# Attention scores in column-tiled products, and P and h turned without DMA transposes

**Profile.** How to read it: one execution, slowest core, us unless ns; L and a number is a source line. 1 busy time by engine, 2 the same in 40 slices (tenths; PEclk the granted TensorE clock), 3 DMA queues, 4 the chain that set the end, 5 groups by cost and what they waited for, 6 DMA issues and landing times.

```text
span 1501.9 us, 21375 instructions; the slowest of 8 cores (1493.3 to 1502.0 us)
## 1 busy us (share of the span) xinstructions
PE 1417.1 (94%) x8720; PEld 668.3 (44%) x8720; DVE 763.9 (51%) x1476; ACT 486.0 (32%) x825; POOL 149.1 (10%) x185
## 2 busy tenths in 40 slices
PE   5999999999999999999999999999999979987784
PEld 2444444444444444444444444444444447752221
DVE  2344334534543543543445344345445537789987
ACT  3331022122122122122122212222212137888997
POOL 0000000000000000000000000000001022201554
PEclk9999999999999999999999999999999989986777
DMA  8984004646362753476345474446324276612447
GB/s 272 319 252 124 0 17 73 96 71 91 72 122 46 113 91 65 88 109 90 71 91 94 62 120 89 64 85 116 60 56 97 53 223 226 197 51 78 163 164 257
DMA packets 224450, 170.11 MB, mean 113 GB/s; under 512 B 175296, under 2 KB 191824, under 8 KB 223328
## 3 DMA queue, kind: packets, MB, share of 16 engines
q1 hardware_dynamic: 217008, 135.90, 38.2%
q0 software_dynamic: 6912, 32.30, 11.4%
q10 hardware_dynamic: 432, 0.54, 0.1%
HBM read 118.62 MB, written 41.94 MB: 107 GB/s over the span
## 4 chain that ended last, share of the span: by engine, by line
PE 83%; ACT 7%; DMA 5%; DVE 3%; issue 2%; SPq 1%; DVEq 0%; ACTq 0%
PE ps L393 29%; PE ps L407 28%; PE ps L382 7%; PE ps L369 7%; PE ps L441 3%; ACT arenaA L691 3%; PE ps L322 2%; PE ps L460 2%; DMA arenaA<-arenaA 2%; PE ps L528 1%; PE ps L420 1%; DMA vw<-wqt 1%; DMA vw<-wkt 1%; ACT arenaA L704 1%; DMA vw<-wo 1%
## 5 line engine op out<-in xcount | busy, mean ns | idle before, releaser
L407 PE MATMUL ps<-vw,arenaA 128*128 128x512 bf16 x2048 | 452.7, 379 | 4.1 <-DMA arenaA<-arenaA 2.4
L393 PE MATMUL ps<-xT,arenaA 128*128 128x512 bf16 x2048 | 452.5, 379 | 0.8 <-ACT arenaA L633 0.8
L407 PEld LDWEIGHTS ps<-vw,arenaA 128*128 128x128 bf16 x2048 | 200.2, 98 | 246.3 <-DMA arenaA<-arenaA 3.4
L819 DVE TENSOR_REDUCE small<-ps 128x1 f32<-128x512 f32 x256 | 175.0, 684 | 253.4 <-PE ps L393 249.7
L633 ACT ACTIVATE arenaA<-ps,small 128x1024 bf16<-128x1024 f32 x128 | 141.5, 1110 | 497.2 <-DVE small L832 497.2
L393 PEld LDWEIGHTS ps<-xT,arenaA 128*128 128x128 bf16 x2048 | 198.2, 98 | 233.0 <-ACT arenaA L633 1.1
L853 DVE SCALAR_TENSOR_TENSOR arenaA<-ps,small,arenaA 128x1024 f32<-128x1024 f32 x32 | 41.1, 1284 | 151.1 <-PE ps L407 151.1
L382 PE MATMUL ps<-xT,arenaA 128*128 128x512 bf16 x512 | 111.8, 379 | 0.0
L691 ACT ACTIVATE arenaA<-ps 128x1024 bf16<-128x1024 f32 x107 | 107.7, 1054 | 10.8 <-PE ps L528 10.3
L369 PE MATMUL ps<-arenaA,xT 128*128 128x512 bf16 x512 | 110.8, 379 | 0.0
L626 ACT ACTIVATE arenaA<-ps,ubias 128x512 bf16<-128x512 f32 x64 | 44.0, 688 | 163.1 <-PE ps L382 163.1
(11 more groups left out here) (101 smaller groups left out, 1004.0 us busy)
## 6 DMA issues: line engine op xcount, KB each, us to landing
vw<-xt SPq DMA_DIRECT2D x32, 512.0 KB, 10.1
arenaA<-x SPq DMA_DIRECT2D x32, 512.0 KB, 8.3
y<-arenaA SPq DMA_DIRECT2D x33, 256.0 KB, 3.1
f1b<-f POOLq DMA_DIRECT2D x32, 256.0 KB, 6.9
hsp<-arenaA POOLq DMA_DIRECT2D x32, 256.0 KB, 4.6
f2b<-f POOLq DMA_DIRECT2D x32, 256.0 KB, 7.3
arenaA<-f1b SPq DMA_DIRECT2D x32, 256.0 KB, 3.6
vw<-f2b SPq DMA_DIRECT2D x8, 1024.0 KB, 6.2
```

Source lines behind the costliest of these rows:

```text
L393: mm = e.matmul(bank(kb), A[:, QP + c * 512 + (i % 4) * 128:QP + c * 512 + (i % 4 + 1) * 128], B[:, c * S + h * 2048 + kb * 512:c * S + h ...
L407: mm = e.matmul(bank(bk), A[:, PT + (n % 2) * 2048 + kt * 128:PT + (n % 2) * 2048 + (kt + 1) * 128], V[:, (h * 16 + kt) * 1024 + v * 512:( ...
L819: e.reduce_max(sm(n // 2, kb), bank(kb), AX.X)._wait_ge(t_sc, 4 * n + kb + 1).then_inc(v_mx, 1)
```

**Starting point.**

| what | value |
|---|---|
| median of 3 runs | 1505.99 us (1502.02 to 1669.03) |
| the profiled execution | 1503.55 us, span of its slowest core 1501.9 us |
| TensorE busy | 1417.1 us, 94% of the span |
| VectorE busy | 763.9 us, 51% |
| ScalarE busy | 486.0 us, 32% |
| hardware DMA queue q1 | 217008 packets, 135.90 MB, 38.2% of 16 engines |
| two thirds of the span, the slices of the attention loop | TensorE 9 tenths or more in every one, granted clock 9 tenths or more |

**Computes.**

```
# x: (8, 4096, 1024); one batch element per core
qkv = x @ W_qkv + b_qkv;  q, k, v = split(qkv)
attn = softmax(q @ k.T / 32)                    # 4096 x 4096 for each element
x = layernorm(x + (attn @ v) @ W_out + b_out)   # this is h
grouped = x.reshape(-1, 16, 1024)               # 16 neighbouring tokens
logits = einsum('btd,des->btes', grouped, controller) + tie
perm = (logits == logits.max(over t))           # one token of 16 for each expert
sel = einsum('btd,btes->besd', grouped, perm)
inner = relu(einsum('besd,desf->besf', sel, f1) + bias)
inter = einsum('besf,esfd->besd', inner, f2)
x = layernorm(x + einsum('besd,btes->btd', inter, perm))
```

**Patch.** P is no longer turned by DMA. The 32 x 32 block transpose of VectorE turns only within blocks, so the scores are laid out to suit it: each product now takes 32 queries as weights (group g), against one quarter (a) of the keys in alternate runs of 32, and writes partitions 32a to 32a + 31 of bank g. One 128 x 512 bank then holds 32 queries, with the keys spread over partitions and columns. Scores of a half tile are 128 products of 32 weight columns in place of 32 of 128 columns; the same 2048 keys stream past each 32 queries. The context product is as before.

The maximum of a query is now spread over four groups of partitions, and so is its sum; small copies between partitions, a reduction and copies back gather them. The exponentials go bank by bank (4 of 512 columns in place of 2 of 1024). For h, VectorE turns blocks and 16 small DMA copies bring them to their partitions; the last two tiles are turned by TensorE and copied by ScalarE. The first part of product1(1) stands a little earlier at the end of the loop.

```diff
         def scores(n):
             i, h = n // 2, n % 2
-            for kb in range(4):
+            for g in range(4):
                 for c in range(NC):
-                    w = ready(*(taken(kb) if c == 0 else []), *([(c_q, n + c + 1)] if n % 8 == kb == 0 else []))
-                    mm = e.matmul(bank(kb), A[:, QP + c * 512 + (i % 4) * 128:QP + c * 512 + (i % 4 + 1) * 128],
-                                  B[:, c * S + h * 2048 + kb * 512:c * S + h * 2048 + (kb + 1) * 512], start=c == 0, stop=c == NC - 1)
-                    mm._maybe_wait_ge(w)
+                    w = ready(*(taken(g) if c == 0 else []), *([(c_q, n + c + 1)] if n % 8 == g == 0 else []))
+                    q0 = QP + c * 512 + (i % 4) * 128 + g * 32
+                    for a in range(4):
+                        mm = e.matmul(bank(g)[quad(a), :].rearrange("p (k j) -> p k j", j=32), A[:, q0:q0 + 32], keys_of(c, h, a),
+                                      start=c == 0, stop=c == NC - 1, tile_position=(0, 32 * a))
+                        mm._maybe_wait_ge(w if a == 0 else None)
                 mm.then_inc(t_sc, 1)
-                free[kb] = (c_ex, 2 * n + kb // 2 + 1)
+                free[g] = (c_ex, 4 * n + g + 1)
...
+    def keys_of(c, h, a):
+        return B[:, c * S + h * 2048:c * S + (h + 1) * 2048].rearrange("p (k a j) -> p a k j", a=4, j=32)[:, a]
...
         def exponent(n):
             i, h = n // 2, n % 2
-            for p in range(2):
-                w = ready(*([pt_at(n - 1, p)] if n >= 1 else []), (v_hb, 3 * n + 3))
-                a = e.activation(A[:, P + p * 1024:P + (p + 1) * 1024], PS[:, p * 1024:(p + 1) * 1024], AF.Exp, bias=sm(i, 8), scale=SCALE,
-                                 accum_out=sm(i, 10 + 2 * h + p))
+            for g in range(4):
+                w = ready(*([(v_pt, 2 * (n - 1) + g // 2 + 1)] if n >= 1 else []), (v_hb, 8 * n + 8))
+                a = e.activation(A[:, P + g * 512:P + (g + 1) * 512], bank(g), AF.Exp, bias=score_bias(n)[:, g:g + 1], scale=SCALE,
+                                 accum_out=part_sum(i)[:, h * 4 + g:h * 4 + g + 1])
                 a._maybe_wait_ge(w).then_inc(c_ex, 1)
...
         def half_bias(n):
             i, h = n // 2, n % 2
-            w = ready(*([(c_ex, 2 * n)] if n else []), (v_mx, 4 * n + 4))
-            e.reduce_max(sm(i, 4), sm(i, 0, 4), AX.X)._maybe_wait_ge(w).then_inc(v_hb, 1)
-            w = ready((v_c, i + 1), (v_hb, 3 * n + 1))
-            e.tensor_tensor(sm(i, 6 + h), sm(i, 4), sm(i, 5), ALU.add)._maybe_wait_ge(w).then_inc(v_hb, 1)
-            e.tensor_scalar(sm(i, 8), sm(i, 6 + h), sm(i, 5), -SCALE, ALU.subtract, ALU.mult)._wait_ge(v_hb, 3 * n + 2).then_inc(v_hb, 1)
+            for a in range(1, 4):
+                w = ready((v_mx, 4 * n + 4))
+                c = e.tensor_copy(part_max(n)[0:32, 4 * a:4 * a + 4], part_max(n)[quad(a), 0:4])
+                c._maybe_wait_ge(w).then_inc(v_hb, 1)
+            parts = part_max(n)[0:32].rearrange("p (a g) -> p g a", a=4)
+            m = group_max(i)[:, 4 * h:4 * h + 4]
+            e.reduce_max(m, parts, AX.X)._wait_ge(v_hb, 8 * n + 3).then_inc(v_hb, 1)
+            for a in range(4):
+                w = ready(*([(c_ex, 4 * (n - 1))] if n >= 2 else []), (v_hb, 8 * n + 4))
+                c = e.tensor_scalar(score_bias(n)[quad(a), :], m, -SCALE, None, ALU.mult)
+                c._maybe_wait_ge(w).then_inc(v_hb, 1)
+
+        def turn(n):
+            src = A[:, P:P + 2048].rearrange("p (g k j) -> p g k j", g=4, j=32)
+            dst = turned(n).rearrange("p (k g q) -> p g k q", g=4, q=32)
+            for p in range(2):
+                w = ready(*([(t_ct, n - 1)] if n >= 2 else []), (c_ex, 4 * n + 2 * p + 2))
+                e.transpose(dst[:, 2 * p:2 * p + 2], src[:, 2 * p:2 * p + 2])._maybe_wait_ge(w).then_inc(v_pt, 1)
...
-        def turn(n):
-            for p in range(2):
-                if n >= 2 and p == 0:
-                    e.wait_ge(t_ct, n - 1)
-                a = e.dma_start(pt_of(n, p).rearrange("p (c r) -> p c r", c=8), A[:, P + p * 1024:P + (p + 1) * 1024], transpose=True)
-                a._wait_ge(c_ex, 2 * n + p + 1).then_inc(l_pt[(n % 2) * 2 + p], 16)
```

On VectorE, half_bias has 8 operations (3 before), weights_of of a tile 20 (7 before), and its place in the queue is maximum(a, 2), maximum(a, 3), row_const, half_bias(a), turn_h, turn(a), weights_of, with a = n + 1:

```diff
                 half_bias(a)
+                if i2 is not None and i2 < NT - 2:
+                    turn_h(i2)
+                turn(a)
                 if a % 2 == 1:
                     weights_of(a // 2)
```

The copies that bring turned h to its partitions:

```diff
-        def turn_h(i):
+        def move_h(i):
             if i >= 2:
                 e.wait_ge(t_lg, i - 1)
-            a = e.dma_start(HTV(i).rearrange("p (c r) -> p c r", c=8), HV(i), transpose=True)
-            a._wait_ge(v_h, i + 1).then_inc(l_ht[i % 2], 16)
+            for a in range(4):
+                for d in range(4):
+                    m = e.dma_start(HTV(i)[quad(d), a * 256:(a + 1) * 256], SCR[quad(a), d * 256:(d + 1) * 256])
+                    m._maybe_wait_ge((v_th, i + 1) if a == d == 0 else None).then_inc(l_ht[i % 2], 16)
```

More of the change, by code:

```diff
@@ L102, in sems @@
         return [sem(name + str(k)) for k in range(n)]
-    l_st, l_x, l_pt, l_hs, l_ht = sems("l_st", 8), sems("l_x", 3), sems("l_pt", 4), sems("l_hs", 2), sems("l_ht", 2)
+    l_st, l_x, l_hs, l_ht = sems("l_st", 8), sems("l_x", 3), sems("l_hs", 2), sems("l_ht", 2)
     l_bc, l_bo, l_cb, l_id, l_fb, l_gl, l_tie = (sem("l_" + k) for k in ("bc", "bo", "cb", "id", "fb", "gl", "tie"))
@@ L108, in build_nc @@
     l_hr, l_ya, l_yb, l_yl = sems("l_hr", 16), sems("l_ya", 8), sems("l_yb", 5), sems("l_yl", 8)
[L110 to L114, removed]
+    t_am, t_u, t_wc, t_w2, t_co, t_val, t_q, t_sc, t_ct, t_lg, t_tp, t_ga, t_p1, t_p2, t_cb, t_ht = (
+        sem("t_" + k) for k in ("am", "u", "wc", "w2", "co", "val", "q", "sc", "ct", "lg", "tp", "ga", "p1", "p2", "cb", "ht"))
+    c_fed, c_am, c_w2, c_q, c_ex, c_wx, c_ln, c_rs, c_sel, c_in, c_po, c_l2, c_fin, c_fst, c_ht = (
+        sem("c_" + k) for k in ("fed", "am", "w2", "q", "ex", "wx", "ln", "rs", "sel", "in", "po", "l2", "fin", "fst", "ht"))
     v_eps, v_bcb, v_fed, v_am, v_w2, v_ub, v_wc, v_co, v_val, v_mx, v_c, v_hb, v_wt, v_m1, v_m2 = (
         sem("v_" + k) for k in ("eps", "bcb", "fed", "am", "w2", "ub", "wc", "co", "val", "mx", "c", "hb", "wt", "m1", "m2"))
-    v_bn, v_agg, v_h, v_ch, v_kp, v_sel, v_in, v_po, v_sw, v_st, v_ag, v_sh, v_fst = (
-        sem("v_" + k) for k in ("bn", "agg", "h", "ch", "kp", "sel", "in", "po", "sw", "st", "ag", "sh", "fst"))
+    v_bn, v_agg, v_h, v_ch, v_kp, v_sel, v_in, v_po, v_sw, v_st, v_ag, v_sh, v_fst, v_pt, v_th = (
+        sem("v_" + k) for k in ("bn", "agg", "h", "ch", "kp", "sel", "in", "po", "sw", "st", "ag", "sh", "fst", "pt", "th"))
     g_pb, g_fst = sem("g_pb"), sem("g_fst")
@@ L170, in x_at, with turned, part_max, group_max @@
         return l_x[i % 3], 16 * (i // 3 + 1)
[L172 to L176, removed]
+    def keys_of(c, h, a):
+        return B[:, c * S + h * 2048:c * S + (h + 1) * 2048].rearrange("p (k a j) -> p a k j", a=4, j=32)[:, a]
+    def turned(n):
+        return A[:, PT + (n % 2) * 2048:PT + (n % 2 + 1) * 2048]
+    quad = lambda a: slice(32 * a, 32 * a + 32)
+    def part_max(n):
+        return BN[:, 32 + (n % 2) * 16:48 + (n % 2) * 16]
+    def group_max(i):
+        return BN[0:32, 64 + (i % 2) * 8:72 + (i % 2) * 8]
+    def score_bias(n):
+        return BN[:, 80 + (n % 2) * 4:84 + (n % 2) * 4]
+    def part_sum(i):
+        return BN[:, 88 + (i % 2) * 8:96 + (i % 2) * 8]
+    SUM4, GSUM = BN[0:32, 104:136], BN[0:32, 136:144]
     def hs_at(i):
@@ L181, in ht_at, with ht_of @@
     def ht_at(i):
-        return l_ht[i % 2], 16 * (i // 2 + 1)
+        return (l_ht[i % 2], 256 * (i // 2 + 1)) if i < NT - 2 else (c_ht, i - NT + 3)
+    def ht_of(i):
+        return HTV(i).rearrange("p (a c q) -> p a c q", a=4, c=8)
     def value_bank(s):
@@ L389, in scores, with turn_h @@
             i, h = n // 2, n % 2
-            for kb in range(4):
+            for g in range(4):
                 for c in range(NC):
-                    w = ready(*(taken(kb) if c == 0 else []), *([(c_q, n + c + 1)] if n % 8 == kb == 0 else []))
-                    mm = e.matmul(bank(kb), A[:, QP + c * 512 + (i % 4) * 128:QP + c * 512 + (i % 4 + 1) * 128],
-                                  B[:, c * S + h * 2048 + kb * 512:c * S + h * 2048 + (kb + 1) * 512], start=c == 0, stop=c == NC - 1)
-                    mm._maybe_wait_ge(w)
-                mm.then_inc(t_sc, 1)
-                free[kb] = (c_ex, 2 * n + kb // 2 + 1)
+                    w = ready(*(taken(g) if c == 0 else []), *([(c_q, n + c + 1)] if n % 8 == g == 0 else []))
[4 more added lines that the diff above has]
+                        mm._maybe_wait_ge(w if a == 0 else None)
+                mm.then_inc(t_sc, 1)
+                free[g] = (c_ex, 4 * n + g + 1)
+        def turn_h(i):
+            bk = chosen_bank(i)[0]
+            w = ready(*taken(bk), (v_h, i + 1))
+            for c in range(NC):
```

(69 more changed lines are left out.)

19 lines of the change are left out of this document (1 added, 18 removed).

**Outcome.** Slower: a run takes 3.7% more time than it did.

The changed kernel takes 1559.35 us (median of 4 runs, 1557.02 to 1562.73). Beside the kernel before the ratio is 1.037, 95% interval 1.0323 to 1.0416: 3.7% slower, some 55 us. The forecast was 1519 us with a range up to 1556. An execution in which the cores of one die ran at a lower granted clock and over 1% longer than the others, such as the 1669.03 us of the kernel before, is left out here of every ratio and of every median over cores.

A forecast was written before the change was run, and what follows sets the result against it. The prediction took TensorE to bound the attention loop and summed 1506 + 15 (passages between product forms) + 1 (VectorE's work reaching TensorE) - 3 (DMA transposes gone at first and last tiles) = 1519 us, range 1503 to 1556.

The forecast's parts named there:

- TensorE bounds the loop, so taking the DMA transposes away gives almost nothing inside it: Attention loop, 300 to 1190 us: TensorE busy 887 of 890 us, DMA transposes already hidden, so removing them gains almost nothing.
- Four products of 32 weight columns run side by side, at the pace of one of 128: New scores: four 32-column products on four quadrants run together, so 128 of them stream as long as the 32 before.
- Passages cost 0.11 us, two in a half tile, 15 us: TensorE's path: each switch between product forms costs about 0.11 us, two per half tile, 64 half tiles, +15 us.
- VectorE's load goes from 13 to 23 us of 28 in a tile and fits: VectorE per tile: transposes 5.6 us and 23 small operations 4 us raise its load to about 23 of 28 us.
- strongest way up: bf16 block transposes cost double, VectorE fills 28 us, maxima come late, or TensorE can't keep up: 1560 us or more.
- little of it reach TensorE; I allow 1 us: Attention loop: VectorE's added work should fit in the tile and delay TensorE little, +1 us allowed.
- 2 to 3 us gained at the first and last tiles: Around the first and last tiles, removing DMA transposes may gain 2 to 3 us in all.

**Why the prediction was wrong.**

**The main cause** is a buffer, not a speed. VectorE's block transpose of h (the finished tile) writes a scratch buffer, and 16 small copies empty it. They are issued one by one on a single queue, in 9.8 to 14.8 us a tile over the loop. row_const, VectorE's row sums of x times a constant row, puts an output that nobody reads into the same buffer, so it waits for the copies: 77.7 us in all, in 22 of 32 tiles. Its sum is not urgent, but in VectorE's queue it stands in front of the bias of the next half tile. So the exponentials come late, and TensorE waits 24.1 us for ScalarE to free its PSUM banks, where it had waited 0.8, and ran two groups of scores after such waits at a lowered clock (9.93 and 8.78 us for 7.09). With row_const moved behind the transposes of P (the exponentials) on VectorE, and nothing else changed, the kernel took 1534.0 us instead of 1559.4. With four of the sixteen copies and the order kept, it took 1531.3. With half of the block transposes of P left out and the wait kept, it took 1549.6 and the wait stayed at 78.6 us. These three ran on one chip, so the two without the wait and the one with it compare without a change of chip.

**The second cause** is the column-tiled form of the scores. With row_const behind the transposes and the scores in their old form, the kernel took 1511.5 us against 1534.0 with the new form: 22.5 us on the slowest core. 14 of them are passages between the forms of product, 0.44 us a tile. In the rest the clock has a part: with row_const moved, cores 0 and 1 had a granted clock of 0.98 in the loop where core 5 had 1.00, and took 1534 and 1537 us where cores 4 to 7 took 1518 to 1520. Why it falls there is open. It was not seen with VectorE's work and plain scores (all cores 1507 to 1510 us), but that kernel ran on another chip. Tiled scores alone in the kernel before cost 22 us on the first chip; tiled scores and tiled context, with as many passages, cost 12 us on the second. So what goes beyond the passages may belong to the chip, and no run here tells the two apart.

**Away from the slowest core** the shares are different. The median span of cores 4 to 7 was 1497 to 1501 us in the kernel before, 1507 with VectorE's work and plain scores, 1519 with the tiled scores added, and 1554 in the changed kernel. There the wait for the copies is worth 35 us, the tiled form 11 and VectorE's work 7 to 10.

Point by point, as the prediction put it:

- **TensorE bounds the loop, so taking the DMA transposes away gives almost nothing inside it**: right. TensorE was busy 887 of 890 us before, and with plain scores and row_const moved, where all DMA transposes are gone, it was busy 918 of 922 where the kernel before was busy 919.
- **Four products of 32 weight columns run side by side, at the pace of one of 128**: right. 128 of them take 7.02 us until the next group of the other form starts and 6.91 until one of the same form, as 32 of 128 columns did.
- **Passages cost 0.11 us, two in a half tile, 15 us**: right in the trace (14 us), on cores whose clock stays up. "TensorEngine Tiling (Array Packing)" of the Trainium skill, section Tiling Modes, says that a change of tiling mode drains TensorE. The trace fits it, with 0.10 to 0.11 us more at each change and nothing between groups of one mode. For the slowest core the term was smaller than the 22.5 us that the form as a whole measured.
- **VectorE's load goes from 13 to 23 us of 28 in a tile and fits**: right, and even a little high. (716.0 - 434.8) / 32 = 8.8 us were added. A bf16 block transpose of 1024 elements took 1.245 us, not the 1.11 that the prediction took from a float32 transpose, and not double, as its strongest way up had it.
- **"little of it reach TensorE; I allow 1 us"**: this is the step that failed. It was an account of busy time. It asked whether VectorE has room in 28 us, not what VectorE's queue stands still for. The diff had the answer: row_const gained a wait for the copies of the tile two before, the copies were 16 issues where one DMA transpose had been, and row_const stood ahead of the bias of the half tile. The wait was worth 25 us on the slowest core and 35 on cores 4 to 7, and VectorE's own work 4 us and 7 to 10, where 1 us was allowed for both.
- **2 to 3 us gained at the first and last tiles**: wrong in sign. The 2.2 us for which TensorE waited for DMA transposes went, but with plain scores and row_const moved TensorE waited some 8 us at the loop's end (3.0, 2.3, 1.5 and 1.4), mostly behind VectorE's longer list of small operations, and 4 us of loss remained (1511.5 beside 1507.5; the interval of the ratio makes it 1 to 7 us).
- **VectorE so full that the maxima come late, 1560 us or more**, the strongest way up: the time came out, the reason did not, so that much was luck. In a tile with 4.35 us of waiting, the fourth maximum ended within 2 us of the scores (571.5 and 569.6 us in the timeline); what came late was the bias behind it, for a buffer.

On the slowest core the loss splits as 1507.5 + 4.0 (VectorE's work, at the loop's end) + 22.5 (tiled form) + 25.3 (the wait for the copies) = 1559.3 us. Each term is the difference of two of the times above, so the sum has to come out and confirms nothing. The times come from three sets of runs, in which the kernel before took 1502.0 and 1506.0 us (two runs), 1507.2 and 1507.5 us (medians); on which chip the changed kernel itself ran is not on record.

**What to carry to other kernels.**

When an engine takes over work that a DMA did, list the waits that the change adds to each engine's queue, and what stands behind each of them. An instruction whose result is not urgent must not wait in front of one whose result is; a scratch buffer that only catches an unread output should not be shared with anything that a DMA still reads. Many small copies on one queue cost their issuing in a row, so hold their total against the time until the buffer is wanted again. And where plain and column-tiled products alternate, count the passages, not the products.

**What the runs showed of the hardware that was not expected.**

- One issue of a small copy (32 partitions of 512 bytes) took a median of 0.576 us on the issuing queue, and at most 4.1; from issue to landing a median of 1.8 us passed. Sixteen in a row took 9.8 to 14.8 us to issue, where one DMA transpose of the same tile had been issued in 1.22 us.
- Column-tiled products with their own weight loads, 256 instructions in 6.91 us (27 ns each), kept full pace for a whole loop where the clock stayed up, on all four quadrants, with moving data of their own for each quadrant or the same for all.
- In the kernel with row_const moved, TensorE was busy 918 of 922 us in the loop on core 1 and yet ran at a mean granted clock of 0.98, while cores 2 to 5, as busy, had 1.00. With plain scores and otherwise the same work, on another chip, core 1 ran at 1.00. The cause is open.
